# Edge attention of a graph layer: score sums of four tiles in one product, transposed one-hots built by ScalarE

## The edit

The broadcast sums of scores of the four tiles of a group come from one product (32 rows by 4 x 42 columns) instead of four (8 rows by 42 columns each); `z_live` keeps all 4 x 4 blocks (score tile by place tile), and the turn of the finished sums picks the four diagonal ones with 16 products instead of 8. The sums of edges outside their window are loaded into rows of `z_live` instead of a tile of their own, and the separate addition at the end is gone.

The transposed one-hot is no longer made by a cast, transposes and a copy. During the projections the edges' places are also computed in rows (`rel_rows`, one row of 512 for each group) and stored in DRAM; this needs the firsts of the windows spread over partitions, which go out to DRAM and back. SyncE loads the rows of two groups into all partitions, and ScalarE makes the one-hot as Relu(1 - (place - w)^2). The products of the edge attributes and the spread of Q are issued two groups ahead instead of one, and some of the work of each turn moves by one group. `z_live` is cleared by GpSimd before the gathers instead of by VectorE.

```diff
@@ -329,6 +337,8 @@
                     sp.dma_start(first_t[:, :], first.rearrange("(a g) -> a g", a=1).to_broadcast([P, NG])).then_inc(ends_landed, 16)
+                if k == 5:
+                    sp.dma_start(dst_r, dst_rows.rearrange("(p q) e -> p (q e)", q=TILES)).then_inc(rows_landed, 16)
             sp.dma_start(src_t[:, 0:SLOTS * TILES], src[:, 0:SLOTS * TILES]).then_inc(idx_landed[0], 16)
@@ -347,6 +357,15 @@
                     sp.dma_start(q_block((c - 4) * BLK), q_st[0:BLK // TILES, c - 4].rearrange("p j k d -> p j (k d)")).then_inc(q_stored, 16)
+                if c == 9:
+                    sp.wait_ge(setup_step, 5)
+                    sp.dma_start(first_row.rearrange("(a g) -> a g", a=1), first_t[0:1, :]).then_inc(first_moved, 16)
+                if c == 11:
+                    sp.wait_ge(first_moved, 16)
+                    sp.dma_start(first_r[:, :], first_row.rearrange("(p q) -> p q", q=TILES)).then_inc(first_moved, 16)
+                if c == 18:
+                    sp.wait_ge(rel_made, 1)
+                    sp.dma_start(rel_rows.rearrange("(p q) e -> p (q e)", q=TILES), rel_r).then_inc(rel_stored, 16)
             def stray_loads(g):
@@ -361,6 +380,14 @@
             sp.wait_ge(inside_done, 1)
+
+            def load_places(t, u):
+                turn, s, n = group(t, u)
+                pair = s // 2
+                if not early(n, 2 * RELS):
+                    sp.wait_ge(ohT_squared, n - 2 * RELS + 2)
+                both = rel_rows[ds(n, 2), :].rearrange("(a g) e -> a (g e)", a=1).to_broadcast([P, 2 * EG])
+                sp.dma_start(rel_wide[:, pair % RELS, :], both).then_inc(rel_landed[pair % RELS], 16)
 
@@ -378,7 +405,7 @@
                 sp.wait_ge(z_turned, t)
-                sp.dma_start(z_add[:, 0:size], z_far[:, ds(n0, size)]).then_inc(fin_z, 16)
+                sp.dma_start(z_live[ZROWS:ZROWS + HEADS, 0, 0:size], z_far[:, ds(n0, size)]).then_inc(fin_z, 16)
 
@@ -397,12 +424,15 @@
                         load_finished_z(t, t * BLK - BLK, BLK)
+                    if u % 2 == 0:
+                        load_places(t, u)
                     load_edges(t, u)
                     load_range(t, u)
-                    if u == 14 and turn != TURNS - 1:
+                    if u == 15 and turn != TURNS - 1:
                         sp.wait_ge(q_lo, t + 3)
...
 
+            sp.wait_ge(rel_stored, 16)
             edge_turn(0)
@@ -452,6 +483,9 @@
                 pool.wait_ge(st_stored, 16)
+
+            pool.wait_ge(rel_made, 1)
+            nc.gpsimd.memset(z_live[0:ZROWS], 0.0).then_inc(z_moved, 1)
 
@@ -525,28 +559,24 @@
 
-            def triple(t, u, k):
-                _, s, n = group(t, u, k)
-                act.wait_ge(onehot_done, n + 1)
+            def place(t, u, k):
+                turn, s, n = group(t, u, k)
+                pair = s // 2
+                if s % 2 == 0:
+                    act.wait_ge(rel_landed[pair % RELS], 16 * (turn * (SLOTS // (2 * RELS)) + pair // RELS + 1))
                 if not early(n, 4):
-                    act.wait_ge(ohT_ready, n - 3)
-                thrice = onehot[:, s % 8].unsqueeze(3).to_broadcast([P, TILES, WIN, PARTS])
-                nc.scalar.copy(onehot_b[:, s % 4].rearrange("p j (w k) -> p j w k", k=PARTS), thrice).then_inc(onehot_cast, 1)
-
-            def turned(t, u, k):
-                _, s, n = group(t, u, k)
-                act.wait_ge(ohT_ready, n + 1)
-                if not early(n, 2):
-                    act.wait_ge(qe_ready, n - 1)
-                nc.scalar.copy(ohT[:, s % 2, :], ohT_b).then_inc(ohT_copied, 1)
+                    act.wait_ge(qe_ready, n - 3)
+                nc.scalar.activation(ohT[:, s % 4, :], rel_wide[0:ROWS, pair % RELS, s % 2 * EG:(s % 2 + 1) * EG], ACT.Square, bias=minus_w[0:ROWS, :]).then_inc(ohT_squared, 1)
+                act.wait_ge(ohT_squared, n + 1)
+                nc.scalar.activation(ohT[:, s % 4, :], ohT[:, s % 4, :], ACT.Relu, scale=-1.0, bias=ones[0:ROWS, :]).then_inc(ohT_made, 1)
 
...
                 nc.scalar.activation(score_ps[s % 2], sclip[:, s % 2, :], ACT.Exp).then_inc(exp_done, 1)
-                if not early(n, 2):
-                    act.wait_ge(agg_ready, n - 1)
-                nc.scalar.activation(score[:, s % 2, :], sclip[:, s % 2, :], ACT.Exp).then_inc(score_kept, 1)
+                if not early(n, 4):
+                    act.wait_ge(agg_ready, n - 3)
+                nc.scalar.activation(score[:, s % 4, :], sclip[:, s % 2, :], ACT.Exp).then_inc(score_kept, 1)
 
@@ -687,23 +713,12 @@
 
-            def turns(t, u, k):
-                _, s, n = group(t, u, k)
-                pe.wait_ge(onehot_cast, n + 1)
-                if not early(n, 1):
-                    pe.wait_ge(ohT_copied, n)
-                for j in range(TILES):
-                    last = pe.transpose(ohT_b[:, j * P:(j + 1) * P], onehot_b[:, s % 4, j, :], ident_b[:, :])
-                last.then_inc(ohT_ready, 1)
-
             def spread_q(t, u, k):
...
                 pe.wait_ge(win_landed[s % EARS], 16 * twice(turn, s))
-                pe.wait_ge(ohT_copied, n + 1)
-                if not early(n, 2):
-                    pe.wait_ge(msg_done, n - 1)
+                pe.wait_ge(ohT_made, n + 1)
                 for j in range(TILES):
-                    last = pe.matmul(qe_ps[s % 2][:, j * P:(j + 1) * P], ohT[:, s % 2, j * P:(j + 1) * P], q_win[:, s % EARS, :], start=True, stop=True)
+                    last = pe.matmul(qe_ps[s % 2][:, j * P:(j + 1) * P], ohT[:, s % 4, j * P:(j + 1) * P], q_win[:, s % EARS, :], start=True, stop=True)
                 last.then_inc(qe_ready, 1)
@@ -717,31 +732,22 @@
                 _, s, n = group(t, u)
-                pe.wait_ge(onehot_done, n + 1)
                 pe.wait_ge(score_kept, n + 1)
                 pe.wait_ge(msg_done, n + 1)
-                if not early(n, 2):
-                    pe.wait_ge(agg_added, n - 1)
                 for j in range(TILES):
                     pe.matmul(msg_ps[s % 2], kv[:, s, j, D:KV], onehot[:, s % 8, j, :], start=(j == 0), stop=(j == TILES - 1))
-                for j in range(TILES):
-                    last = pe.matmul(z_ps[s % 2][32 * j:32 * j + HEADS, :], score[:, s % 2, j * HEADS:(j + 1) * HEADS], onehot[:, s % 8, j, :], start=True, stop=True)
-                last.then_inc(agg_ready, 1)
+                places = onehot[:, s % 8].rearrange("p j w -> p (j w)")
+                pe.matmul(z_ps[s % 2], score[:, s % 4, :], places, start=True, stop=True).then_inc(agg_ready, 1)
 
...
                     to = zT_ps[0:parts, j * HEADS:(j + 1) * HEADS]
-                    pe.matmul(to, z_live[0:ZROWS, j * parts:(j + 1) * parts], gather8[0:ZROWS, :], start=True, stop=False)
-                    last = pe.matmul(to, z_add[:, j * parts:(j + 1) * parts], ident[0:HEADS, 0:HEADS], start=False, stop=True)
-                last.then_inc(z_turned, 1)
-
-            def turn_last_z(parts):
-                pe.wait_ge(far_added, 1)
-                pe.wait_ge(agg_added, NG)
-                for j in range(TILES):
-                    last = pe.matmul(zT_ps[0:parts, j * HEADS:(j + 1) * HEADS], z_live[0:ZROWS, j * parts:(j + 1) * parts], gather8[0:ZROWS, :], start=True, stop=True)
+                    for c in range(TILES):
+                        pick = sel0 if c == 0 else ident[0:ZROWS, c * HEADS:(c + 1) * HEADS]
+                        rows = ZROWS + HEADS if c == 0 else ZROWS
+                        last = pe.matmul(to, z_live[0:rows, c, j * parts:(j + 1) * parts], pick[0:rows, :], start=(c == 0), stop=(c == TILES - 1))
                 last.then_inc(z_turned, 1)
@@ -755,11 +761,6 @@
                 for u in range(SLOTS):
-                    if u + 2 < left:
-                        turns(t, u, 2)
-                    if u + 1 < left:
-                        spread_q(t, u, 1)
-                        edge_product(t, u, 1)
                     if u == 1 and turn != TURNS - 1:
@@ -768,17 +769,20 @@
                             turn_back(t, QP)
+                    if u + 2 < left:
+                        edge_product(t, u, 2)
                     sum_range(t, u)
-
-            turns(0, 0, 0)
-            turns(0, 1, 0)
-            spread_q(0, 0, 0)
-            edge_product(0, 0, 0)
+                    if u + 2 < left:
+                        spread_q(t, u, 2)
+
+            for u in range(2):
+                edge_product(0, u, 0)
+                spread_q(0, u, 0)
             edge_turn(0)
...
             edge_turn(TURNS - 1)
-            turn_last_z(LASTB // TILES)
+            turn_z(TURNS, NG, LASTB // TILES)
             turn_back(TURNS, LASTB // TILES)
@@ -799,10 +803,14 @@
             nc.vector.memset(eps_ln[:, :], LN_EPS)
-            dve.wait_ge(consts_made, 3)
-            nc.vector.tensor_copy(ident_b[:, :], ident[:, :])
+            dve.wait_ge(consts_made, 4)
             nc.vector.tensor_scalar(centre[:, :], ident[:, :], -1.0 / D, None, ALU.add)
```

(131 more changed lines are left out.)

2 lines of the change are left out of this document (removed).

## The program it belongs to

```python
Q = (x @ WQ).reshape(N, H, dh); K = (x @ WK).reshape(N, H, dh); V = (x @ WV).reshape(N, H, dh)
Eh = (edge_attr @ WE).reshape(-1, H, dh)
score = K[src] * Q[dst] / jnp.sqrt(jnp.float32(dh)) * Eh
score = jnp.exp(jnp.clip(score.sum(-1, keepdims=True), -5.0, 5.0))
wV = jax.ops.segment_sum(V[src] * score, dst, num_segments=N)
Z = jax.ops.segment_sum(score, dst, num_segments=N)
h = x + (wV / (Z + ATTN_EPS)).reshape(N, D)
mean = h.mean(axis=0); var = jnp.mean((h - mean) ** 2, axis=0)
y = (h - mean) * jax.lax.rsqrt(var + BN_EPS) * bn_gamma + bn_beta
out = _layernorm(x + y, axis=-1)
```

## The kernel as it stood

| | |
|---|---|
| time, median of 3 | 2219.67 us (2218.91 to 2219.81) |
| profiled execution | 2219.72 us, span 2217.8 us |
| PE / PEld busy | 1776.8 us (80%) / 1645.3 us (74%) |
| DVE busy | 1645.7 us (74%) |
| ACT busy | 698.9 us (32%) |
| POOL busy | 1615.0 us (73%) |
| DMA | 399.30 MB, mean 180 GB/s |
| mean granted TensorE clock | 0.736 |

### One profiled run, no edit

The page is one execution under the profiler, slowest core; times in us unless marked ns, Lnnn a source line. Parts: engine busy times, 40 slices in busy tenths (PEclk is TensorE's granted clock), DMA queues, the critical chain, the costliest instruction groups (busy, mean ns, idle before and its releaser), DMA issues.

```text
span 2217.8 us, 50056 instructions
## 1 busy us (share of the span) xinstructions
PE 1776.8 (80%) x14450; PEld 1645.3 (74%) x14450; DVE 1645.7 (74%) x3709; ACT 698.9 (32%) x1852; POOL 1615.0 (73%) x1696
## 2 busy tenths in 40 slices
PE   9688888878777887887777887787777888888876
PEld 8677777867767877777777776776777777777775
DVE  6677777777777777777777777777777777777776
ACT  3223333332333332333333333233232333333226
POOL 0677777777777777777777777777777777777755
PEclk9667677687787767777767678768687676777678
DMA  9756666556655555665655665665656566566564
GB/s 375 222 169 179 174 174 177 171 173 179 174 173 174 174 174 168 179 179 163 180 173 173 178 174 168 179 175 172 175 174 178 168 179 177 166 175 174 169 223 116
DMA packets 221059, 399.30 MB, mean 180 GB/s; under 512 B 94606, under 2 KB 102110, under 8 KB 220256
## 3 DMA queue, kind: packets, MB, share of 16 engines
q0 software_dynamic: 79728, 217.82, 33.6%
q1 hardware_dynamic: 141168, 180.01, 27.0%
HBM read 368.11 MB, written 29.55 MB: 179 GB/s over the span
## 4 chain that ended last, share of the span: by engine, by line
POOL 65%; issue 22%; PE 7%; DVE 3%; DMA 2%; DVEq 0%; ACT 0%; SPq 0%; POOLq 0%; ACTq 0%
POOL ring L468 65%; PE agg_ps L726 2%; DMA ring<-kv_rows,src_t 1%; PE eh_ps L715 1%; PE agg_ps L646 1%; PE eh_ps L646 1%; PE qe_ps L646 1%; DVE kq L1012 1%; DVE ssum L1015 1%; DVE ysq L1075 0%; DVE ring L874 0%; PE ohT_ps L696 0%; PE aux_ps L737 0%; PE aux_ps L736 0%; DVE kq L1006 0%
## 5 line engine op out<-in xcount | busy, mean ns | idle before, releaser
L468 POOL DMA_INDIRECT ring<-kv_rows,src_t x1661 | 1581.7, 952 | 565.9 <-issue 502.8
L726 PE MATMUL agg_ps<-onehot,ring 128*128 128x42 f32 x3328 | 580.4, 338 | 407.2 <-DVE ring L874 406.1
L726 PEld LDWEIGHTS agg_ps<-onehot,ring 128*128 128x128 f32 x3328 | 553.8, 252 | 460.4 <-DVE onehot L948 356.0
L715 PE MATMUL eh_ps<-we_sb,ea 128*128 128x128 f32 x3328 | 661.1, 362 | 0.0
L715 PEld LDWEIGHTS eh_ps<-we_sb,ea 128*128 128x128 f32 x3328 | 591.9, 266 | 0.0
L1006 DVE TENSOR_TENSOR kq<-ring,qe_ps 128x512 f32<-128x512 f32 x416 | 284.3, 683 | 393.5 <-DMA ring<-kv_rows,src_t 319.4
L546 ACT ACTIVATE qe_ps<-sclip 128x32 f32<-128x32 f32 x416 | 83.6, 201 | 1269.0 <-DVE sclip L1017 1263.3
L1012 DVE TENSOR_TENSOR kq<-kq,eh_ps 128x512 f32<-128x512 f32 x416 | 286.1, 688 | 64.4 <-PE eh_ps L715 22.6
L534 ACT CAST onehot_b<-onehot 128x504 bf16<-128x504 f32 x416 | 254.2, 611 | 169.2 <-DVE onehot L948 167.8
L1015 DVE TENSOR_REDUCE ssum<-kq 128x32 f32<-128x512 f32 x416 | 285.4, 686 | 14.3
L874 DVE TENSOR_TENSOR ring<-ring,qe_ps 128x512 f32<-128x512 f32 x416 | 281.9, 678 | 0.1
(11 more groups left out here) (116 smaller groups left out, 861.3 us busy)
## 6 DMA issues: line engine op xcount, KB each, us to landing
ea<-in_edgeT SPq DMA_DIRECT2D x416, 256.0 KB
ring<-kv_rows,src_t POOLq DMA_INDIRECT x1661
q_win<-q_rows SPq DMA_DIRECT2D x416, 31.5 KB
kv_rows<-ring SPq DMA_DIRECT2D x24, 512.0 KB, 12.6
q_rows<-q_st SPq DMA_DIRECT2D x27, 360.0 KB
ring<-in_xT SPq DMA_DIRECT2D x12, 512.0 KB, 8.9
xq<-in_xT SPq DMA_DIRECT2D x25, 240.0 KB
xs<-in_xT SPq DMA_DIRECT2D x25, 240.0 KB
```

The source lines that it names most:

```text
L468: pool.indirect_dma_start(out=kv[:, s, j, :], out_offset=None, in_=kv_rows, in_offset=bass.IndirectOffsetOnAxis(ap=src_t[:, n * TILES + j: ...
L715: last = pe.matmul(eh_ps[s % 2][:, j * P:(j + 1) * P], ea[:, s % EARS, j * P:(j + 1) * P], we_sb[:, :], start=True, stop=True)
L726: pe.matmul(msg_ps[s % 2], kv[:, s, j, D:KV], onehot[:, s % 8, j, :], start=(j == 0), stop=(j == TILES - 1))
```

## Measured

Slower: a run takes 1.4% more time than it did.

The changed kernel takes 2249.73 us (median of 6, 2247.94 to 2253.65), the kernel before 2219.29 us (median of 6): ratio 1.0142, 95% interval 1.0129 to 1.0155. It is slower by 30 us, outside the predicted range. By span of the profiled executions it is 2246.4 against 2217.8 us, plus 28.6.

What follows compares the result with a forecast made beforehand. The prediction took GpSimd's 1661 gathers of 0.95 us to bound the whole edge stage; 2219.7 us plus 0 for the middle, 7 for the start and 2.5 for the tail gave 2229 us, range 2221.5 to 2235.

Steps and rivals of the forecast that it cites:

- the three terms: Parts of the edge stage's time: middle of the gathers 0 us, start plus 7 us, tail plus 2.5 us.
- I give the middle 0 us: Between first and last gather: GpSimd hardly waits, so changed work on other engines, wider moves and place loads add 0 us.
- The start: 7 us forecast: Before the first gather: VectorE loses some 10 us to the firsts' round trip, 2 absorbed, 1 to 2 returned; plus 7.
- The tail: 2.5 us forecast: After the last gather: two VectorE operations fewer, but 32 score-sum passes instead of 8; net plus 1 to 4, say 2.5.
- two prices for the 32 passes: Last turn of the score sums: 7.3 us at the earlier pace, about 3.9 if the clock doubles, against 1.82 before.
- The 1.3 us expected from two removed VectorE operations: Before the last group: two VectorE operations of 0.65 and 0.66 us leave the chain.

## Looking back

### Why the prediction was wrong

The kernel became 30 us slower, 2249.7 against 2219.3 us, where 2229 us was forecast. The direction and the frame were right: GpSimd's gathers run back to back from the first to the last, the work that the change takes from TensorE and ScalarE gave nothing back, and the time is set at both ends of the gathers and by whatever stretches them. (By busy time TensorE and ScalarE weren't even relieved: 1871.3 us instead of 1776.8, and 795.2 instead of 698.9.) Each of the three terms was too small. The main cause of the 30 us is that wider copies on VectorE hold up GpSimd's gathers, about 15 us; the later start costs 11.1, the end 6.6. These are differences of the profiled executions, in which the ordinary step from gather to gather was 1.2501 us after and 1.2532 before, which hides 5.1 us of the loss.

**"I give the middle 0 us" was the step that failed.** The prediction took GpSimd's 0.95 us for a constant, since GpSimd waits for nobody, and put the wider moves of the live sums off the path as VectorE work. They are VectorE work, but copies of floats from SBUF to SBUF on VectorE hold up a gather on GpSimd. The change makes these copies 1.7 to 2.9 times as long (1.14 and 0.57 us a turn instead of 0.40 and 0.34), and in each of the 26 turns the gather beside both takes longer, 1.63 us on average. Before, the short copies did this in only three turns of 26 (1.03 to 1.18 us), which is why the mean of 0.95 us gave no warning. Steps longer than 1.3 us carry 22.2 us of excess against 6.8. With the two copies made by ScalarE the gathers beside them took 0.94 to 0.95 us, their whole stretch 2082.3 instead of 2097.4 us and the kernel 2235.4 us (beside a kernel before of 2215.8). In the kernel before, one more copy of 32x1920 floats a turn between unused tiles cost 18.6 us. This is shown from both sides, and it is the largest single cause of the loss: about 15 us.

The Trainium skill has this on its page SBUF — State Buffer, section "SBUF: two separate sides": VectorE and GpSimd share a pair of ports, one instruction takes it whole, and a float copy from SBUF to SBUF on VectorE keeps GpSimd from writing the descriptors of its DMAs. The trace agrees: the gather at 375.49 us ends 0.21 us after the second copy. It agrees in the other direction too: three first copies that began during a gather (at 130.90, 294.24 and 1587.31 us) took 1.28 to 1.37 us instead of 1.14, while the gathers kept their 0.94 to 0.95.

**The start: 7 us forecast, 11.1 measured.** The forecast let VectorE lose 10 us to the table of firsts that goes to DRAM and back, had 2 of them absorbed and 1 to 2 returned by a drained queue. In the changed kernel the way to the first gather does run through this: the table took 12.2 us to DRAM and 4.0 back, was there at 52.3 us instead of 48, and VectorE lost 12.0 us. The last piece of rows went out 12.7 us later than before, and the drained queue returned 1.6 (2.71 us to land instead of 4.30). So the way was right; it was the loss that was put too low and the absorption too high.

But the forecast missed a second way of nearly the same length. With the round trip taken out, the last piece went out 8.3 us earlier and the first gather still came at 73.5 instead of 73.9 us, because the queue was now full and the piece took 10.65 us to land. The load of 832 KB to 104 partitions, which the prediction left out of the sum, costs 5.1 us by itself on the kernel before: 2 us for its bytes, and about 3 because the queue moves 230 GB/s instead of 415 while the load is in it. Without load and round trip the first gather came at 65.9 us, 3.05 us later than before. The queue's work alone is thus good for 10.6 of the 11.1 us, and taking out the round trip shows almost nothing; the round trip without the load wasn't run.

**The tail: 2.5 us forecast, 6.6 measured.** The forecast took a value between two prices for the 32 passes that replace 8 in the last turn of the score sums, 7.3 us at the pace of before and 3.9 at twice the clock. They took 7.5 us instead of 1.82. The granted clock was 0.50 of full speed (1.2 GHz) during them, and it was 0.50 already during the eight passes of before; in both kernels TensorE had waited for the last group shortly ahead of them (busy 0.18 of the 2 us from 2158 before, 1.24 of the 3 us from 2180 after). With the 8 passes put back the last turn took 1.81 us again. So the low clock was the one to take. The 1.3 us expected from two removed VectorE operations didn't come: VectorE starts on the last group 6.9 us after the last gather, 6.4 before, and the last turn of the sums starts 13.8 us after it, 12.9 before.

11.1 + 10.4 + 6.6 + 0.5 = 28.6 us is the whole difference of the profiled spans. With the copies on ScalarE, the round trip gone and one product for each tile in the last turn, the kernel was still 11.6 us above before; its first gather still came 11.0 us later, and its tail was 3.8 us longer.

What stays open: why the queue runs at half rate while the load of 104 partitions is in it (its shape, or where its rows lie, was not varied); why without the round trip the load costs 7.6 us, and only 5.1 on the kernel before; and what sets the ordinary step of an execution. VectorE's wait of 6.39 us for TensorE in the last turn can be read from the trace: TensorE works through the 32 passes of a turn from 2140.15 to 2147.37 us, at a granted clock of 0.50, and comes to the next spread of Q only at 2151.57. What this wait adds to the time was not measured.

### What to carry to other kernels

When one engine issues back to back and sets the time, look for what lengthens its instructions, not only for what it waits for: sort the durations of the one instruction, take the long ones, and see what the other engines run beside them. Copies that seem free on a half-idle VectorE belong on ScalarE if GpSimd issues gathers all the time: here the move took ScalarE longer (1.79 and 0.87 us instead of 1.14 and 0.57) and the kernel, by its ratio, some 12 us less. Where a queue is full until the event that starts the next stage, every added load counts by the time that it holds the queue. When an edit removes a wait and the time stays, look at what the chain goes through now: a second delay of the same length may have stood behind the first, and then both must go before either shows.

### What the runs showed of the hardware

- A gather beside two adjacent float copies from SBUF to SBUF on VectorE (32x1920 and 32x808) took 1.63 us on average instead of 0.948, beside a single one of 32x1920 in 25 of 26 cases 1.68 to 1.81; beside a clearing of 32x1920 floats 0.949 us; beside the same copies on ScalarE 0.94 to 0.95. Beside copies of 0.40 and 0.27 us it was held in 3 of 26 turns.
- Some gathers were also held beside an addition of two float tiles in SBUF: 5 of the 31 beside `acc` + `xs` took 1.13 to 1.42 us.
- While a load of 832 KB to 104 partitions with 8 KB packets was in the queue, the queue moved 230 GB/s though fully busy, with 593 ns for an 8 KB packet instead of 309.
- In a full queue 0.5 KB landed 17.6 us (before) and 22.5 us (after) after its issue, as late as the large transfers ahead of it.
- The step from one gather to the next is 1.250 us in some executions and 1.253 in others, 5 us of the time, with either kernel.
